# The delta rule written out: 64 units with constant addresses instead of a loop over the heads

### Which function is being tuned?

```python
A = jnp.where(strict, -(k_beta @ jnp.swapaxes(k, -1, -2)) * decay, 0.0)
attn = jax.scipy.linalg.solve_triangular(eyeC - A, eyeC, lower=True, unit_diagonal=True)
v_c = attn @ v_beta
...
attn_i = jnp.where(lower, q_i @ jnp.swapaxes(k_i, -1, -2) * d_i, 0.0)
v_new = v_i - kcd_i @ state
o_i = q_i * jnp.exp(g_i)[..., None] @ state + attn_i @ v_new
```

### What does the change do?

The loop is gone on all five engines, and with it `opening`, `body` and `closing`. One list of events runs over all 64 units, with `n` counting from 0 to 63; `turn` is dropped from every call of `at` and `stage`, so each wait has a constant value and each address is a constant. All edits of the other lines follow from that (`at(turn, n)` becomes `at(n)`, `last_head and n == UNITS - 1` becomes `n == ALL - 1`), and they are left out here.

```diff
-            def at(turn, n, per=1, count=None):
-
-                return (EARLY + n) * per + (per if count is None else count) + turn * (UNITS * per)
+            def at(n, per=1, count=None):
+
+                return (EARLY + n) * per + (per if count is None else count)
+
+            ALL = UNITS * NK
...
-            def plan(engine, windows, first=None, last=None):
-
-                return [(what, win + lag, win) for win in windows for what, lag in ORDER[engine]
-                        if (first is None or win + lag >= first) and (last is None or win + lag < last)]
-
-            AHEAD = max(LAG.values())
-            opening = {engine: plan(engine, range(-AHEAD, 0), first=0) for engine in ORDER}
-            body = {engine: plan(engine, range(UNITS)) for engine in ORDER}
-            closing = {engine: plan(engine, range(UNITS), last=UNITS) for engine in ORDER}
+            def events(engine):
+
+                return [(what, win + lag) for win in range(-max(LAG.values()), ALL) for what, lag in ORDER[engine] if 0 <= win + lag < ALL]
...
-                    def steps(turn, events, last_head, first=False):
-                        for what, n, win in events:
-                            j, head = n % 2, turn + n // UNITS
+                    def steps():
+                        for what, n in events("tensor"):
+                            j, head = n % 2, n // UNITS
...
-                                    pe.wait_ge(x_ready, at(turn, n, LEVELS, 1))
+                                    pe.wait_ge(x_ready, at(n, LEVELS, 1))
...
-                    steps(0, opening["tensor"], False, True)
-                    with pe.Fori(0, NK - 1) as turn:
-                        steps(turn, body["tensor"], False)
-                    steps(NK - 1, closing["tensor"], True)
+                    steps()
```

More of the change, by code:

```diff
@@ L2073, in steps @@
                             elif what == "gl":
-                                if n % UNITS == 0 and not (first and n == 0):
+                                if n % UNITS == 0 and n:
                                     sp.wait_ge(ex_ready, START + head)
@@ L2180, in steps @@
                             elif what in ("KT", "QT"):
-                                pe.wait_ge(silued[what[0]], at(turn, n))
+                                pe.wait_ge(silued[what[0]], at(n))
                                 for t in range(TS):
@@ L2374, in steps @@
                                 b = int(what[3] == "b")
-                                act.wait_ge(u_filled, stage(turn, n, "C0" if what[2] == "1" else "U0", b))
+                                act.wait_ge(u_filled, stage(n, "C0" if what[2] == "1" else "U0", b))
                                 act.copy(U[:, b, :, :, :].rearrange("p h k e -> p (h k e)"), bu[b][:, :]).then_inc(u_ready, 1)
@@ L2418, in normed, with steps @@
                                        [rstd[:, t:t + 1] for t in each], pair, 2)
-                    def steps(turn, events, final=False):
-                        for what, n, win in events:
-                            j, head, part = n % 2, turn + n // UNITS, n % UNITS
+                    def steps(planned):
+                        for what, n in planned:
+                            j, head, part = n % 2, n // UNITS, n % UNITS
                             if what == "cur":
@@ L2478, in steps @@
                                 v = int(what[5] == "b")
-                                dve.wait_ge(u_filled, stage(turn, n, "R" + what[4], v))
+                                dve.wait_ge(u_filled, stage(n, "R" + what[4], v))
                                 dve.tensor_tensor(rest[:, v, :, :, :].rearrange("p h k e -> p (h k e)"),
@@ L2522, in _ @@
                     cleared_last.then_inc(cleared, 1)
-                    urgent = [event for event in opening["vector"] if event[1] == 0 and event[0] in ("cur", "tapK0", "tapK1", "tapK2")]
-                    steps(0, urgent)
+                    planned = events("vector")
+                    urgent = [(what, 0) for what in ("cur", "tapK0", "tapK1", "tapK2")]
+                    steps(urgent)
                     dve.wait_ge(tables_in, START + 16 * 5)
-                    steps(0, [event for event in opening["vector"] if event not in urgent])
-                    with dve.Fori(0, NK - 1) as turn:
-                        steps(turn, body["vector"])
-                    steps(NK - 1, closing["vector"], True)
+                    steps([event for event in planned if event not in urgent])
                     normed(UNITS - 1)
@@ L2540, in normed, with splits, steps @@
                                       [rstd[:, t:t + 1] for t in each], pair, 2)
-                    def steps(turn, events, final=False):
-                        for what, n, win in events:
-                            j, head, part = n % 2, turn + n // UNITS, n % UNITS
-                            if final and what == "rr1" and n:
-                                normed(n - 1)
+                    def splits():
+                        pool.wait_ge(silued["K"], at(ALL - 1))
+                        pool.wait_ge(silued["Q"], at(ALL - 1))
+                        for i in range(Split.PARTS - 1):
+                            for t in SPLIT:
+                                pool.wait_ge(cast_ready[t], START + i + 1)
+                                if i:
+                                    pool.wait_ge(sub_ready[t], START + i)
+                                pool.tensor_tensor(left[t], left[t] if i else xc[:, t, :, :], bits[t][:, i, :, :], ALU.subtract)\
+                                    .then_inc(sub_ready[t], 1)
+                    def steps():
+                        for what, n in events("gpsimd"):
+                            j, head, part = n % 2, n // UNITS, n % UNITS
+                            if n == ALL - 1 and what == SPLIT_BEFORE:
+                                splits()
+                            if head == NK - 1 and what == "rr1" and part:
+                                normed(part - 1)
                             if what == "gd":
@@ L2652, in _ @@
                     pool.tensor_tensor(eye16[:, :], eye[:, :], ones[:, 0:1].broadcast_to([P, SEQ]), ALU.mult).then_inc(cleared, 1)
-                    steps(0, opening["gpsimd"])
-                    with pool.Fori(0, NK - 1) as turn:
-                        steps(turn, body["gpsimd"])
-                    steps(NK - 1, closing["gpsimd"], True)
+                    steps()
                     normed(UNITS - 1)
```

311 lines of the change are left out of this document (150 added, 161 removed).

### What did one profiled run look like?

One profiled execution on the slowest core, in us unless ns is written; L12 is line 12 of the kernel. 1 busy time (PEld: TensorE's weight loads), 2 busy tenths in 40 slices (PEclk: granted clock), 3 DMA queues, 4 the chain that ended last, 5 costly groups with the idle time before them and its releaser, 6 DMA issues. The chain is left out here.

```text
span 3844.3 us, 101361 instructions
## 1 busy us (share of the span) xinstructions
PE 3404.3 (89%) x37572; PEld 2309.3 (60%) x37572; DVE 2397.0 (62%) x4366; ACT 1956.4 (51%) x5232; POOL 1966.2 (51%) x2830
## 2 busy tenths in 40 slices
PE   9998799886999999999999999999996888588876
PEld 6776466564666666666666666666663544344545
DVE  5555366343777777777777777777774666243433
ACT  1111255323666666666666666666662655244434
POOL 2232433233565655556666556656654455455654
PEclk9999799997999999999999999999996989699998
DMA  2000544001211111111111111111103544355645
GB/s 78 11 16 6 140 116 94 25 1 37 59 47 46 48 39 50 43 54 51 39 48 45 49 40 56 46 47 47 39 28 69 135 122 123 129 167 164 190 143 215
DMA packets 223140, 278.85 MB, mean 73 GB/s; under 512 B 58548, under 2 KB 186872, under 8 KB 216280
## 3 DMA queue, kind: packets, MB, share of 16 engines
q1 hardware_dynamic: 203340, 237.24, 21.8%
q0 software_dynamic: 18432, 34.96, 2.6%
q10 hardware_dynamic: 908, 0.27, 0.1%
HBM read 162.13 MB, written 125.83 MB: 75 GB/s over the span
## 5 line engine op out<-in xcount | busy, mean ns | idle before, releaser
L2169 PE MATMUL head_ring<-gd_xT,head_w 128*128 128x512 f32 x1024 | 522.4, 635 | 14.9 <-DMA head_w<-gd_w 10.4
L2627 POOL TENSOR_TENSOR head_V<-head_V,gd_ones 128x512 bf16<-128x512 f32 x128 | 133.0, 1040 | 475.8 <-DVE head_V L2469 475.8
L1504 POOL DMA_INDIRECT ytok<-exp_arena,exp_cur x256 | 250.7, 979 | 196.9 <-ACT exp_arena L1407 115.5
L2444 DVE SCALAR_TENSOR_TENSOR head_cb_V<-head_ring,head_taps,head_cb_V 128x504 f32<-128x504 f32 (+2 forms) x384 | 279.9, 729 | 12.9 <-ACT head_cb_V L2320 8.2
L2169 PEld LDWEIGHTS head_ring<-gd_xT,head_w 128*128 128x128 f32 x1024 | 181.2, 197 | 153.7 <-issue 130.9
L2178 PE MATMUL head_ring<-head_w,gd_xT 128*128 128x256 f32 x1024 | 258.6, 396 | 3.2 <-DVE head_cb_V L2444 3.0
L2289 PE MATMUL head_by<-head_wo,head_ogT 128*128 128x256 f32 x1016 | 252.8, 392 | 7.9 <-issue 5.3
L2475 DVE TENSOR_TENSOR head_Xs<-head_bx,head_join 128x512 bf16<-128x512 f32 x320 | 220.0, 687 | 62.0 <-PE head_bx L2210 55.8
L1076 DVE TENSOR_REDUCE cf_top<-cf_near 128x4 f32<-128x1024 f32 x128 | 155.2, 1219 | 103.9 <-PE cf_near L917 71.3
L1005 ACT ACTIVATE cf_prob<-cf_score 128x512 f32<-128x512 f32 x256 | 146.7, 604 | 133.1 <-PE cf_score L930 82.8
L2357 ACT CAST head_Tt<-head_btt 128x512 bf16<-128x512 f32 x320 | 191.1, 597 | 37.2 <-PE head_btt L2218 36.0
(11 more groups left out here) (366 smaller groups left out, 9219.3 us busy)
## 6 DMA issues: line engine op xcount, KB each, us to landing
xbuf<-head_blank SPq DMA_DIRECT2D x64, 552.0 KB
exp_arena<-xbuf SPq DMA_DIRECT2D x64, 552.0 KB
head_gi<-scan SPq DMA_DIRECT2D x64, 256.0 KB
ytok<-head_blank SPq DMA_DIRECT2D x64, 256.0 KB
exp_arena<-ytok SPq DMA_DIRECT2D x14, 1024.0 KB, 12.2
moe_w<-moe_w SPq DMA_DIRECT2D x32, 384.0 KB
cb_Q<-qd SPq DMA_DIRECT2D x45, 192.0 KB
cb_K<-kd SPq DMA_DIRECT2D x45, 192.0 KB
```

Source lines behind the costliest of these rows:

```text
L1504: pool.indirect_dma_start(ytok, bass.IndirectOffsetOnAxis(ap=cur[i % AHEAD][s][:, b:b + 1], axis=0), y[i % RESULTS][s][:, b, :], None, bou ...
L2169: last = pe.matmul(b[:, :], w[:, c, FEAT[what]], xT[:, c, n % UNITS * N:n % UNITS * N + N], start=c == 0, stop=c == DC - 1)
L2444: dve.scalar_tensor_tensor(out=out, in0=by_seq(bank_of(f, n))[:, :, 0:SEQ - s], scalar=taps[:, TAP[f], KS - 1 - s:KS - s], in1=out, op0=AL ...
```

### How fast was the old version?

| | us |
|---|---|
| device time, median of 3 | 3709.08 (3703.57 to 3709.77) |
| span of the profiled execution | 3844.3 |
| PE busy in the span | 3404.3 (89%) |
| PE busy, 1200 to 2800 us | 1515.68 of 1600 |
| DVE / ACT / POOL busy, 1200 to 2800 us | 1216.80 / 1039.51 / 966.03 |

### Did it help?

The edit saved 1.7% of the run time.

The changed kernel takes 3646.12 us (median of four runs, 3642.64 to 3647.06) against 3706.68 us for the kernel before on the same chip: a ratio of 0.9833, 95% interval 0.9819 to 0.9847. That is 60.6 us, with 56.7 to 67.1 inside the interval; the forecast was 3645 us. In a later series, with five runs, the same kernel had a ratio of 0.9831 (0.9817 to 0.9845).

The account below looks back on a forecast made before the run. TensorE was taken to bound the kernel; removing 14 taken branches at 4.69 us each saves 65.7 us (45.3 idle, 20.4 low clock), other terms 0, taking 3709.08 us to 3645 us, range 3618 to 3682.

Parts of the forecast that it names:

- What bounds the stage, and the pause as its own loss: Delta rule: TensorE sets the pace; 14 waits at the loop's branch leave it idle for 45.3 us.
- The sum, 14 x 4.69 = 65.7 us: TT0 interval holding the branch, 33.78 us, less the closing's 29.09 us, times 14 taken branches.
- The low clock, 20.4 of the 65.7 us: After each branch pause TensorE runs at 1.2 GHz for 3.4 to 3.5 us; 1.66 us lost in one window.
- Register instructions at nothing: TensorE's 61 register instructions a pass, about 29 us in 15 passes, hidden by queued products: 0 gained.
- Work of the others coming out from behind the pause: Window 0's once-a-head VectorE and GpSimd work would not delay TT0: 0, far bound 17 us.
- Rival 1: The pause was cover: once-a-head work of window 0 delays TT0, price 17 to 45 us, 3662 to 3690 us; chance 0.10.
- slack of 1.5 us: Window 0, pause gone: VectorE has 2.2 us between table pass and TT0 for a mask of 0.687 us.
- Instruction fetch: The longer straight program on TensorE costs 0, with the same 16 packets read a head.
- Rival 4: Straight code runs out of instructions on TensorE; one miss in 8 packets gives +80 us, about 3785 us; chance 0.06.
- From the profile to the timed runs: Whole kernel: span gain of 65.7 us, 1.71%, carried to the 3709.08 us median: 3643.4 to 3645.7, said 3645.
- scaling by 3709.08 / 3844.3: Whole kernel: loss taken to scale with the timed median over the profiled span, giving 3645.7 us.
- unscaled sum: Whole kernel: loss taken as the same in microseconds in the timed runs, giving 3643.4 us.

Follow-up runs that it names:

- first trace: The kernel before, unchanged, in the profile the prediction was read from: span 3844.3 us, 14 heads in 1714.12 us.
- other cut: Against the kernel before, TensorE's loop body cut one step earlier, long Z1 products ahead of the branch, all 14 branches taken: 3670.13 us, ratio 0.9895.
- five-head kernel: Against the kernel before, loop on all engines in passes of five heads, 2 taken branches, register instructions kept: 3650.83 us, ratio 0.9844.
- second profile: The kernel before, unchanged, profiled a second time: 3708.22 us, span 3706.1 us, 14 heads in 1716.37 us.
- dummy body: Body of dummy loops put on TensorE ahead of the delta rule in the written-out kernel, two sets of six; taken branches took 0.21 to 4.28 us.

### Why was the prediction right?

- *What bounds the stage, and the pause as its own loss:* right. The list of PE's waits named the place, the branch's row its length, and both are gone after, with no wait in their place.
- *The sum, 14 x 4.69 = 65.7 us:* right in its mechanism, 2.5 us short in the profile against the first trace. The interval across heads was put at 29.09 us from the closing and is 29.08. The whole difference over 14 heads is 68.2 us against the first trace, 70.4 against the second.
- *The low clock, 20.4 of the 65.7 us:* right. Twelve stretches at 1.2 GHz at the 1.66 us that the prediction read from one of them make 19.9 us. The other cut takes the idle time down to 1.84 us in the mean, and the clock with it stays up behind 13 of the 14 branches, though every one is still taken.
- *Register instructions at nothing:* nearly. The second of a head's four intervals fell from 29.27 to 29.09 us, 0.18 us or 2.5 us over 14 heads, and the 3.1 us of the five-head kernel say the same. The step that missed them compared that interval with the closing's 29.25 us; but that one is 29.24 in the written-out kernel too, so it is long for a reason of its own and was no measure of a window without register instructions.
- *Work of the others coming out from behind the pause:* it did not. Rival 1 asked for a fourth interval above 30.5 us; it is 29.08. The slack of 1.5 us for VectorE's mask was enough and is what it was put at: behind the table pass the mask is done at 1220.90, 1.47 us ahead of TT0 at 1222.37.

```profile
1218.88 1.31 DVE L2427 TENSOR_TENSOR head_gi<-head_gi,head_cap 128x768 f32<-128x768 f32 x1
1220.21 0.69 DVE L2467 TENSOR_TENSOR head_Ti<-head_bx,head_join 128x512 bf16<-128x512 f32 x1
```

- *Instruction fetch:* right in its time, 0, and off in its count. There is no miss in the 14 heads, and 14 packets come in a head where the same 16 were forecast, since the extra ones belong to the taken branches. Rival 4's misses are nowhere; its own terms would have given 3789 us and not 3785.
- *From the profile to the timed runs:* the forecast lay between 3643.4 and 3645.7 us and 3646.12 was measured. The scaling by 3709.08 / 3844.3 had no ground, as the second profile showed: its span is 3706.1 us. The unscaled sum gives 3643.4, and 68.2 us gives 3640.9. The timed difference, 60.6 us, is smaller than that of the 14 heads; the profile after has 2.2 us more ahead of them and 7.2 us more behind them than the second profile of before, and the same kernel in the later series had 1.3 us less ahead and 3.0 us more behind, with a span of 3637.4. That is within the spread of the other stages. The interval of the ratio goes up to 67.1 us: the 65.7 us of the sum lie in it, the 68.2 and 70.4 of the heads just outside. That the median came within 1.1 us of the forecast is therefore partly luck: the heads gained 2.5 to 4.7 us more than was forecast, the other stages took some of it back, and the median of before moved from 3709.08 to 3706.68 us.

### What carries over to other kernels?

The loop on TensorE cost its taken branches and hardly its register instructions. In this kernel that was about 3.2 us of idle time for each, and the idle time then cost another 1.5 us of low clock in the mean; every dummy body of up to 1480 instructions (740 small products) paid 0.2 us instead. Before unrolling everything, write out TensorE alone, or move the cut so that long products stand ahead of the branch: here the first gave all of the gain and the second 38.8 of 60.6 us. To price a loop from a profile, take a marker that occurs once in each window and compare the interval that holds the branch with the same interval where the branch falls through, instead of adding up the waits, since these leave out the clock.

### What did the runs show of the hardware that was not expected?

- A taken branch costs 3.4 to 4.3 us on TensorE for bodies of 1600, 1800, 2200 and 3600 instructions, nearly without regard to size, and 0.21 to 0.24 us for bodies up to 1480 and for the one of 1720. Counted in blocks of 256 instructions, the long ones are those whose body crosses seven block ends or more (an estimate from the places of the second stops).
- TensorE's products issued ahead of the branch go on while it is held: 1.99 us of long products left 1.83 us of idle time of a branch of 3.47 us.
- TensorE's granted clock fell to 1.2 GHz behind 12 of the 14 pauses of 2.98 to 3.57 us in the kernel before, and behind one of the 14 pauses of 1.66 to 2.19 us with the other cut, the longest.
- Straight code was read as fast as it was used, at 8.4 us for a packet in the delta rule (117.5 us for 14). In the dummy loops the packets came every 4 us, from 1000 to 1200 us 40 of them or 5 us apart with the pauses, and deep inside a body no stall was seen; within the first 3 us behind 9 of the 12 long branches of the dummy loops there was a second, shorter one (0.4 to 2.7 us), as if the next block were not there yet.
- The straight program reads less than the loop, 198 packets for 224 over the 14 heads: 3 of the 26 are instructions that have gone, the rest come at 1.6 for each taken branch.
